# Layer 3 of a four-layer graph network on one core: second halves scaled half by half on two engines, and the edge work set two steps behind the node work

## What was changed

1. ScalarE scales every second node group (the even ones), where it scaled every fourth; VectorE scales the odd ones. ScalarE's scaling moves from lag 6 to lag 7.
2. ScalarE takes Ln and Exp for two node groups in one instruction each (128x8 where it was 128x4), once every second group.
3. Every edge part on SyncE is one step later and on TensorE, ScalarE and VectorE two steps later than before beside the node parts; GpSimd's program is as it was. Softplus also moves from before the first to before the second node group of its step, and the edge inverse from before the second to before the fourth.

```diff
+    groups = sh["full"] + (sh["tail_t"] > 0)
...
     def scaled(engine, i):
 
-        if i % 4 == 0:
-            engine.wait_ge(first_made, i // 4 + 1)
+        if i % 2 == 0:
+            engine.wait_ge(even_made, i // 2 + 1)
         else:
-            engine.wait_ge(rest_made, i - i // 4)
+            engine.wait_ge(odd_made, i // 2 + 1)
...
         def inverse(i, k, r, size):
             p, t = size
+            alone = i % 2 == 0 and i == groups - 1
+            if i % 2 == 0 and not alone:
+                return
             act.wait_ge(power_made, i + 1)
             if i >= LOADS:
                 scaled(act, i - LOADS)
-            act.activation(log[0:p, k, 0:t], power[0:p, k, 0:t], ACT.Ln, bias=c["ln_eps"][0:p, :], scale=1.0 / D) \
-                .then_inc(log_made, 1)
+                if not alone:
+                    scaled(act, i - LOADS - 1)
+            parts = [(slice(k, k + 1), size, 1)]
+            if not alone:
+                parts = [(slice(k - 1, k + 1), size, 2)] if size == (128, NT) else [(slice(k - 1, k), (128, NT), 1), *parts]
+            for slots, (p, t), made in parts:
+                act.activation(log[0:p, slots, 0:t], power[0:p, slots, 0:t], ACT.Ln, bias=c["ln_eps"][0:p, :],
+                               scale=1.0 / D).then_inc(log_made, made)
             act.wait_ge(log_made, i + 1)
-            act.activation(inv[0:p, k, 0:t], log[0:p, k, 0:t], ACT.Exp, scale=-0.5).then_inc(inv_made, 1)
-
-        def scale_fourth(i, k, r, size):
-            if i % 4:
+            for slots, (p, t), made in parts:
+                act.activation(inv[0:p, slots, 0:t], log[0:p, slots, 0:t], ACT.Exp, scale=-0.5).then_inc(inv_made, made)
+
+        def scale_even(i, k, r, size):
+            if i % 2:
                 return
...
-        return [(4, measure), (5, inverse), (6, scale_fourth)], None
+            last.then_inc(even_made, 1)
+        return [(4, measure), (5, inverse), (7, scale_even)], None
...
-        def scale_rest(i, k, r, size):
-            if i % 4 == 0:
+        def scale_odd(i, k, r, size):
+            if i % 2 == 0:
                 return
...
-        return [(11, scale_rest)], None
+        return [(11, scale_odd)], None
...
     # layer3_stage: sync, tensor, scalar, vector
-        return [(0, load, 0), (0, load_flags, 0)], None
+        return [(1, load, 0), (1, load_flags, 0)], None
-        return [(0, turn, 0), (1, project, 0)], None
+        return [(2, turn, 0), (3, project, 0)], None
-        return [(0, softplus, 0), (1, inverse, 1)], None
+        return [(2, softplus, 1), (3, inverse, 3)], None
-        return [(0, multiply, 0), (1, product_up, 0), (2, measure, 1), (3, scale, 1)], None
+        return [(2, multiply, 0), (3, product_up, 0), (4, measure, 1), (5, scale, 1)], None
```

More of the change, by code:

```diff
@@ L2155, in second_half_stage @@
     h_in = [sem(f"h_in{k}") for k in range(SECOND_SLOTS)]
-    u2_made, power_made, log_made, inv_made, first_made, rest_made = (
-        sem(k) for k in ("u2_made", "power_made", "log_made", "inv_made", "first_made", "rest_made"))
+    u2_made, power_made, log_made, inv_made, even_made, odd_made = (
+        sem(k) for k in ("u2_made", "power_made", "log_made", "inv_made", "even_made", "odd_made"))
     def scaled(engine, i):
-        if i % 4 == 0:
-            engine.wait_ge(first_made, i // 4 + 1)
+        if i % 2 == 0:
+            engine.wait_ge(even_made, i // 2 + 1)
         else:
-            engine.wait_ge(rest_made, i - i // 4)
+            engine.wait_ge(odd_made, i // 2 + 1)
     def sync(sp):
@@ L2229, in scale_fourth @@
                                       scale=inv[0:p, k, j:j + 1])
-            last.then_inc(first_made, 1)
-        return [(4, measure), (5, inverse), (6, scale_fourth)], None
+            last.then_inc(even_made, 1)
+        return [(4, measure), (5, inverse), (7, scale_even)], None
     def vector(dve):
-        def scale_rest(i, k, r, size):
-            if i % 4 == 0:
+        def scale_odd(i, k, r, size):
+            if i % 2 == 0:
                 return
@@ L2244, in scale_rest @@
                                          inv[0:p, k, j:j + 1], None, ALU.mult)
-            last.then_inc(rest_made, 1)
-        return [(11, scale_rest)], None
+            last.then_inc(odd_made, 1)
+        return [(11, scale_odd)], None
     return {"sync": sync, "tensor": tensor, "scalar": scalar, "vector": vector}
```

## The program it belongs to

```python
def _L3_gnn_ref(h, edge_feat, dist, src, dst, W1, b1, W2, b2, W3, b3):
    ...
    msg = h[src] * edge_feat * bf * cut
    node_h = jax.ops.segment_prod(msg, dst, num_segments=N)
    return _ssp(node_h @ W3 + b3)
...
x = _layernorm(x + _L3_gnn_ref(x, edge_attr_128, edge_weight, src, dst, ...), axis=-1)
```

## Baseline

| stretch, us | PE | DVE | ACT | POOL | granted PE clock | DMA share | GB/s |
|---|---|---|---|---|---|---|---|
| 1850 to 1900 | 34.84 | 38.11 | 35.79 | 37.50 | 0.77 | 0.68 | 197 |
| 1950 to 2000 | 34.82 | 40.39 | 38.02 | 35.75 | 0.79 | 0.83 | 248 |
| 2050 to 2100 | 33.48 | 42.25 | 38.70 | 33.20 | 0.80 | 0.86 | 255 |
| 2100 to 2150 | 22.98 | 31.09 | 31.64 | 5.96 | 0.71 | 0.37 | 112 |
| 2150 to 2200 | 0.00 | 0.00 | 0.00 | 38.27 | 0.50 | 0.14 | 46 |

### Profiler output for the unedited kernel

The page is one execution under the profiler, slowest core; times in us unless marked ns, Lnnn a source line. Parts: engine busy times, 40 slices in busy tenths (PEclk is TensorE's granted clock), DMA queues, the critical chain, the costliest instruction groups (busy, mean ns, idle before and its releaser), DMA issues. The chain is left out here.

```text
span 2271.0 us, 35267 instructions
## 1 busy us (share of the span) xinstructions
PE 1441.7 (63%) x8142; PEld 1093.2 (48%) x8275; DVE 1610.4 (71%) x5772; ACT 1278.8 (56%) x4370; POOL 1363.2 (60%) x1376
## 2 busy tenths in 40 slices
PE   0299999978856656627775216777799637666400
PEld 0188888867842222227664115777565424333200
DVE  7577878877948999979998554555478648888500
ACT  0088988874534545439998226776522237777500
POOL 2577777755777777500000777777546677776277
PEclk9999999999977888769998558998799867778655
DMA  7278888766621111116775327777533268888311
GB/s 254 99 203 233 234 236 237 231 184 181 198 85 47 44 44 43 30 38 219 248 243 181 97 85 240 256 255 237 183 90 101 61 205 241 254 262 245 101 45 44
DMA packets 331157, 369.61 MB, mean 163 GB/s; under 512 B 39286, under 2 KB 224739, under 8 KB 330608
## 3 DMA queue, kind: packets, MB, share of 16 engines
q1 hardware_dynamic: 290224, 286.90, 40.4%
q0 software_dynamic: 40768, 80.87, 13.1%
HBM read 210.02 MB, written 160.50 MB: 163 GB/s over the span
## 5 line engine op out<-in xcount | busy, mean ns | idle before, releaser
L1893 POOL DMA_INDIRECT x<-e_y,by_end_store_at x98 | 96.5, 985 | 330.7 <-DVE e_y L686 303.0
L1064 ACT ACTIVATE d_y<-d_u,d_shift,d_norm_inv 128x128 f32<-128x128 f32 x586 | 243.9, 479 | 0.2 <-issue 0.2
L662 DVE BATCH_NORM_STATS2 d_norm_stats<-d_u 128x6 f32<-128x128 f32 (+1 forms) x782 | 170.5, 281 | 6.8
L2031 POOL DMA_INDIRECT h<-e_y,by_start_store_at x98 | 101.8, 1039 | 79.1 <-issue 43.3
L1084 DVE SCALAR_TENSOR_TENSOR d_u<-d_summed,d_x 128x512 f32<-128x512 f32 x196 | 131.6, 671 | 22.3 <-PE d_summed L1030 12.8
L2323 POOL DMA_INDIRECT last<-e_y,e_store x98 | 96.3, 983 | 76.4 <-DMA last<-h_y 46.8
L1050 ACT ACTIVATE d_x_t<-d_turned 128x512 f32<-128x512 f32 x196 | 113.9, 581 | 48.0 <-PE d_turned L1018 47.8
L1372 POOL DMA_INDIRECT x<-e_y,by_end_store_at x98 | 97.0, 990 | 64.8 <-DVE e_y L686 34.4
L2309 POOL DMA_INDIRECT e_xa<-h,by_end_own_at x98 | 107.8, 1100 | 46.4 <-issue 25.5
L1556 POOL DMA_INDIRECT at_xb<-x,by_end_other_at x98 | 115.6, 1180 | 29.9 <-issue 29.9
L1556 POOL DMA_INDIRECT at_xa<-x,by_end_own_at x98 | 112.7, 1150 | 32.5 <-issue 29.2
(11 more groups left out here) (446 smaller groups left out, 5154.2 us busy)
## 6 DMA issues: line engine op xcount, KB each, us to landing
d_x<-x SPq DMA_DIRECT2D x291, 256.0 KB, 4.8
x<-d_y SPq DMA_DIRECT2D x194, 256.0 KB, 2.2
h<-d_y SPq DMA_DIRECT2D x97, 256.0 KB, 3.8
h_h<-h SPq DMA_DIRECT2D x97, 256.0 KB, 5.1
last<-h_y SPq DMA_DIRECT2D x97, 256.0 KB, 4.3
edge_table<-so_table SPq DMA_DIRECT2D x2, 3234.0 KB
so_table<-edge_attr SPq DMA_DIRECT2D x2, 3136.0 KB
own_ends<-p_own SPq DMA_DIRECT2D x24, 256.0 KB, 3.1
```

The source lines that it names most:

```text
L662: last = dve.bn_stats(nm["stats"][0:p, s, j, :], rows[:, j, :])
L1064: last = act.activation(y[0:p, s, j, 0:128], u[0:p, s, j, :], ACT.Identity, scale=norm["inv"][0:p, s, j:j + 1], bias=shift[0:p, s, j:j + 1])
```

## Expected

The prediction took a ring of hand-overs, 11.8 us a step, to bound the layer-3 stage, then GpSimd's gathers at 10.9 us. Shorter steps and a shorter end gave 2274 - 19 - 11 = 2244 us, range 2226 to 2260.

## On the chip

Change in run time: -1.7%.

The changed kernel takes 2236.01 us (median of four runs, 2233.95 to 2238.07) against 2273.51 us (2271.28 to 2275.49) for the kernel before on the same chip: a ratio of 0.9833, 95% interval 0.9821 to 0.9846. The profiled execution took 2235.24 us, its span is 2233.5 us. Up to the layer-3 stage the two traces run alike: the first of its gathers in the chain stands at 1813.8 us in both.

The account below looks back on a forecast made before the run.

Parts of the forecast that it names:

- The ring: Layer-3 stage: hand-overs between VectorE, TensorE and ScalarE set the 11.8 us step; softplus behind one more node group opens it.
- The second opening: Layer-3 stage: VectorE's last scaling of a step needs an inverse made before softplus; no saving of its own in the sum.
- What limits next: Layer-3 step after the change: GpSimd's eight gathers and their issue, 10.9 us; about 21 steps x 0.9 = 19 us saved.
- The end of the stage: After the last edge group's multiply: two steps of node work instead of three, one step's worth, about 11 us, gained.
- The other side: Layer-3 stage: DMA engines serve later, ScalarE becomes a ring of 12.2 us a step; 2279 us; chance of slower 0.04.

## Review

### Why the prediction was right, and the term that was mis-sized

**Main cause.** The kernel is 37.5 us faster (2236.0 against 2273.5 us, ratio 0.9833) because the order in which the engines take their work was changed, not because work was taken away. With the new order alone, and VectorE and ScalarE scaling as before, the kernel took 2235.4 us; with the halved scaling and paired Ln and Exp alone it took 2271.1 us against 2274.3 us. The order works in two parts that add up: moving softplus behind one more node group, alone, gave about 22 us (2274.3 to 2252.5 us), and the two-step lag, with the edge inverse's new place, the other 17 us (2252.5 to 2235.4 us). The lag and the inverse's place were not run apart.

**The ring and its opening: right in the main.** The prediction said that no engine was full, that the step of 11.8 us was a ring of hand-overs (scan, projection, softplus, squares, inverse, scaling, and the scan again), and that softplus's new place opens it. The runs bear it out from both sides. That one place alone in the kernel before gave 2252.5 us, 21.8 us less; the changed kernel with that place taken back took 2258.1 us, 22.0 us more, and its chain shows the ring again, 12.1 us a turn. The trace agrees with the Trainium skill, "Trainium Architecture — The Big Picture", section "What this means for kernel authors", that a matmul on TensorE doesn't hold up a copy on VectorE unless a semaphore stands between them: here such waits, strung through each engine's fixed order, made engines busy 35 to 40 us of 50 run at one pace. The two-step lag shifts the edge work by the same distance on TensorE, ScalarE and VectorE and leaves the ring as it is; only the one place by which softplus moved further than the rest cuts it. One link of the ring the prediction did not name: the projection writes the one PSUM tile that VectorE's `z` (the last part of softplus) of the group before still reads, and it was `z`, behind another scaling on VectorE, and not the scan, that came last:

```profile
PE e_out_ps L2344 <- DVE e_z L2415: 9.5, 12, 1.0
```

(kernel before, 1950 to 2100 us). What a second such tile would give was not run.

**The second opening: not there.** The prediction counted two openings, softplus's place and, beside it, that VectorE's last scaling of a step needs an inverse made before softplus; it added 1.4 us less work for VectorE. The two are one: with the halved scaling and paired Ln and Exp but softplus and the lags as before, that inverse is still made behind softplus, VectorE waited 32.0 us for inverses between 1950 and 2100 us where it had waited 22.2, and the kernel took 3.2 us less. What is taken off an engine on a ring that it doesn't fill comes back largely as a wait. In the sum this had no term of its own, so it cost the forecast nothing.

**What limits next: right in size, half of the reason.** The prediction put the new step at GpSimd's eight gathers, 10.9 us, and the gain at 21 x 0.9 = 19 us. The step came out at 10.76 us (24 steps from 1829.0 to 2087.2 us) and the last multiply 20.9 us earlier. GpSimd issues its gathers all but back to back in the changed kernel, and their count matters far more than the bytes: with one gather of eight left out the kernel took 2218.4 us, 17.7 us less, for 2% of the bytes; with 13% of the bytes left out and all gathers kept, 2232.7 us. The Trainium skill, "DMA: Bandwidth & Descriptors", section "SWDGE vs HWDGE vs iDMA", says that software on GpSimd works out the descriptors of the DMAs that it issues; the two runs agree with that, since the count of gathers made the time and the bytes hardly did. But issue alone would have given 1.3 us a step for the missing gather, and the step fell by 0.8 us. A second ring stands right behind it, which the prediction did not have: VectorE's `u`, the sum that reads the gathered rows, frees their buffers; the next gathers go out and the last of them lands 4.5 to 6.6 us later (the chain of the changed kernel from 1976 to 2048 us); and only then comes the multiply that leads to the next `u`. With seven gathers GpSimd waited 0.8 us a step for that `u`. How close this ring is to setting the step with eight gathers isn't shown.

**The end of the stage: right in kind, too small in size. This is the term that was mis-sized.** The prediction counted three steps of node work behind the last edge group's multiply before and two after, and took one step, 11 us, for it. The measured term is 16.6 us: the last node store landed 33.4 us behind the last multiply before and 16.8 us after. The count was wrong. By the lags, the node groups whose turn to be scaled comes behind the last multiply on VectorE are 85 to 97 before the change (4 x 24 - 11 = 85) and 93 to 97 after it (4 x 26 - 11 = 93): 13 and 5, so two steps' node groups less, not one. They cost less than two full steps (8 groups in 16.6 us, 2.1 us each), since most of them came with little edge work: in the kernel before, ScalarE took the last six groups, with no softplus left beside them, from 2126.2 to 2136.9 us, 1.8 us each, where a full step takes 2.9 us a group. This term and the 2 us of the other give 2244 - 2236 = 8 us: (20.9 - 19) + (16.6 - 11) = 7.5.

**The other side did not come.** ScalarE as a new ring of 12.2 us a step was the rival, a figure for which the prediction gave no sum; ScalarE rose from 38.0 to 42.1 us of 50, and the step fell to 10.76 us. Later landings at the higher rate of the DMA engines, 270 GB/s for 248, cost little at most: with 13% of the bytes left out the kernel was 3.3 us faster, which is not clear of the noise.

### What to carry to other kernels

Where several engines are all three quarters busy and the step is longer than any of them needs, follow the chain once round: the place at which one engine's fixed order puts a waiting instruction ahead of independent work is worth more than the work itself (here one place, 22 us; a third of VectorE's node scaling less, 3 us). When a final phase waits for one stream only, let the other stream lag: its last work hides behind the final phase, and what is gained is counted in groups of the awaited stream that are left behind the last shared event, by the lags. And before pricing an opened ring, find the next floor, here the number of gathers that GpSimd issues and not their bytes, and the ring behind that, here the one through the gathers' buffers.

### What the runs showed of the hardware

TensorE's clock is part of such a ring. The eight projection matmuls of an edge group took 1.91 us in one step of the changed kernel and 1.05 us in the next; the granted clock of these two stretches, 2009.70 to 2012.00 and 2019.60 to 2020.90 us, is the last column but two (0.50 and 1.00):

```profile
2009.70:2012.00 2.30, 2.26 (x10) 2.14 (x11) 2.12 (x11) 0.00 (x0) 1.18 (x2) 0.50 0.88 299
2019.60:2020.90 1.30, 1.27 (x10) 1.26 (x11) 1.27 (x5) 1.30 (x11) 0.99 (x2) 1.00 1.09 329
```

These are the two levels, 1.2 and 2.4 GHz. Ahead of the first pair of transposes and projection TensorE had stood 3.64 us waiting for the scan; ahead of the second projection it had waited 1.68 us. In the kernel before, five projections in a row between 1990 and 2050 us took 1.91 or 1.92 us each. What the level is worth on a closed ring shows in the kernel with the halved scaling alone, where the ring turned once with either:

```profile
1984.16 1.12 ACT h_squares L2206 x8
1996.27 1.12 ACT h_squares L2206 x8
2007.34 1.12 ACT h_squares L2206 x8
```

The first turn, 12.1 us, has a projection of 1.91 us in it, the second, 11.1 us, one of 1.05 us. That kernel's 3.2 us may well be such faster turns; this was not separated. The Trainium skill, "TensorE: Matmul & The Clock Gate", section "HAM oscillation — how this bites in real kernels", describes a kernel whose matmuls start every round at the lower clock after a wait for data; the five projections of the kernel before agree with it, their wait being one for VectorE. In two of these five steps, though, the four transposes right behind that wait still took 0.63 us, where they took 1.09 us in the other three, and only the projection after them took 1.91 us.
